# Taking each node's own loop out of the edge list on chip, in a graph layer on one core

**Profiler page.** How to read it: one execution, slowest core, us unless ns; L and a number is a source line. 1 busy time by engine, 2 the same in 40 slices (tenths; PEclk the granted TensorE clock), 3 DMA queues, 4 the chain that set the end, 5 groups by cost and what they waited for, 6 DMA issues and landing times.

```text
span 4061.1 us, 40868 instructions
## 1 busy us (share of the span) xinstructions
PE 1707.0 (42%) x10770; PEld 1554.7 (38%) x10770; DVE 2950.1 (73%) x4884; ACT 1241.3 (31%) x2269; POOL 3053.7 (75%) x3229
## 2 busy tenths in 40 slices
PE   3144444434444444444435444444444434444444
PEld 2133443434333334343434433343343434343333
DVE  2067777777777777787778777777777777777777
ACT  0123233333323333332323323333332333333332
POOL 7777777777777777777777777777777777777776
PEclk6566666667666676666666766676666667666666
DMA  8455555555556565555556555565555555556554
GB/s 244 119 169 173 171 171 172 172 171 171 176 166 178 165 179 172 171 172 171 172 171 174 174 169 174 169 179 174 171 172 171 171 171 171 175 168 178 165 179 119
DMA packets 347127, 695.47 MB, mean 171 GB/s; under 512 B 128517, under 2 KB 216875, under 8 KB 346639
## 3 DMA queue, kind: packets, MB, share of 16 engines
q0 software_dynamic: 152352, 413.02, 36.0%
q10 hardware_dynamic: 44965, 214.31, 15.5%
q1 hardware_dynamic: 149578, 65.51, 6.1%
HBM read 667.32 MB, written 31.64 MB: 172 GB/s over the span
## 4 chain that ended last, share of the span: by engine, by line
POOL 64%; issue 22%; DVE 6%; DMA 5%; PE 2%; ACT 0%; POOLq 0%; DVEq 0%; ACTq 0%
POOL arena L580 61%; DMA arena<-table,src_at 5%; POOL held_x L568 3%; PE ps_sum L608 2%; DVE ps_z L746 1%; DVE diff L752 1%; DVE logit L760 1%; DVE hot_en L765 1%; DVE scaled_x L775 1%; PE ps_z L591 0%; PE ps_sum L599 0%; ACT ps_log L673 0%; POOLq L575 0%; DVE square L728 0%; DVE rstd L730 0%
## 5 line engine op out<-in xcount | busy, mean ns | idle before, releaser
L580 POOL DMA_INDIRECT arena<-table,src_at x3076 | 2913.9, 947 | 937.4 <-issue 924.9
L608 PE MATMUL ps_sum<-scaled_x,hot_en 128*128 128x130 f32 x6446 | 1205.4, 360 | 446.4 <-DVE scaled_x L775 436.8
L608 PEld LDWEIGHTS ps_sum<-scaled_x,hot_en 128*128 128x128 f32 x6446 | 1135.1, 270 | 510.3 <-issue 510.2
L746 DVE TENSOR_TENSOR ps_z<-ps_z,arena 128x896 f32<-128x896 f32 x440 | 483.0, 1098 | 776.5 <-DMA arena<-table,src_at 769.1
L673 ACT ACTIVATE ps_log<-logit,b_col 128x7 f32<-128x7 f32 x461 | 124.5, 270 | 2556.6 <-DVE logit L760 2521.7
L599 PE MATMUL ps_sum<-sums,carry_sel 128*128 128x130 f32 x228 | 88.0, 489 | 1305.5 <-DVE sums L781 1305.5
L599 PEld LDWEIGHTS ps_sum<-sums,carry_sel 128*128 128x128 f32 x228 | 57.1, 311 | 1328.0 <-issue 1328.0
L775 DVE TENSOR_TENSOR scaled_x<-arena,ps_log 128x896 f32<-128x896 f32 x440 | 478.0, 1086 | 110.3 <-ACT ps_log L673 109.6
L591 PE MATMUL ps_z<-parts,hot_ne 126*128 126x128 bf16 x3223 | 333.0, 259 | 491.9 <-DVE diff L752 454.9
L752 DVE SCALAR_TENSOR_TENSOR diff<-ps_z,w_rows 128x896 f32<-128x896 f32 x461 | 502.5, 1090 | 15.8
L765 DVE TENSOR_TENSOR hot_en<-ps_log,rel 128x896 f32<-128x896 f32 x461 | 497.4, 1079 | 0.0
(11 more groups left out here) (86 smaller groups left out, 881.3 us busy)
## 6 DMA issues: line engine op xcount, KB each, us to landing
dst_rows<-in_dst ACTq DMA_DIRECT2D x230, 882.0 KB
arena<-table,src_at POOLq DMA_INDIRECT x3076
parts<-parts_of SPq DMA_DIRECT2D x461, 31.5 KB
parts_of<-stage SPq DMA_DIRECT2D x115, 96.0 KB
winT<-in_x_cols SPq DMA_DIRECT2D x115, 64.0 KB
window<-in_x SPq DMA_DIRECT2D x115, 64.0 KB
out<-yout SPq DMA_DIRECT2D x115, 64.0 KB
arena<-in_x_turned SPq DMA_DIRECT2D x25, 250.0 KB, 11.2
```

What stands on the lines that cost most here:

```text
L580: nc.gpsimd.indirect_dma_start(gath[:, slot_of(g) + t, :], None, table, ids)\
L608: last = nc.tensor.matmul(ps_sum[:, 0:SW], hot_en[:, b, t, :], scaled_x[:, b, t, :], start=(g == 0 and t == 0), stop=(stop and t == tiles_ ...
L746: v.tensor_tensor(ps_z[b][:, 0:n, :], ps_z[b][:, 0:n, :], u, ALU.subtract).then_inc(z_read, 1)
```

**Old kernel.**

| What | Value |
| --- | --- |
| time, median of 3 runs | 4058.33 us (4058.28 to 4058.95) |
| the profiled execution's own time, and its span | 4063.02 us, 4061.1 us |
| GpSimd (POOL) busy | 3053.7 us, 75% |
| VectorE (DVE) busy | 2950.1 us, 73% |
| TensorE (PE) busy, and its weight loads | 1707.0 us, 42%; 1554.7 us, 38% |
| ScalarE (ACT) busy | 1241.3 us, 31% |
| mean granted TensorE clock | 0.667 |
| HBM traffic over the span | 172 GB/s |
| chain that ended last | POOL 64%, issue 22%, DVE 6%, DMA 5%, PE 2% |

**Computes.**

```python
# x: 12500 x 128 float32; src, dst: 412500 edges, sorted by dst (stable).
# 200000 random edges, their reverses, and one loop (i, i) for each node,
# which the stable sort leaves at the end of its node's edges.
theta = x[dst] - x[src]
w = sigmoid(relu(theta @ W1 + b1) @ W2 + b2)
agg = segment_sum(w * theta, dst)
indeg = segment_sum(ones, dst)
out = layernorm(x + agg + indeg * (x @ W4 + b4))
```

**Patch.** The edge list is cut into chunks of 3686 listed edges (3660 where the chunk's first batch is a held one), of which VectorE strikes loops out on chip. Each chunk's list lies in one partition; an edge is a loop of its node where the next edge has another dst. Every kept edge is moved left by the number of loops before it, in seven passes (by 1, 2, 4, ... 64, as the bits of its count say), and the first 3584 are kept. Src and the place in the window travel in one word. The lists are then turned by TensorE into the column form that the gathers read, and split; the row form goes through HBM to ScalarE's one-hots. Held batches keep their loops in place, with their entry set to a value that meets no node. A node's in-degree starts at one for its loop.

From the sizes: 412500 edges make 112 chunks (21 of 3660, 91 of 3686) and a tail of 214 edges, so 449 batches in place of 461. Tiles gathered from the table are 112 * 28 + 2 - 147 = 2991, before 3223 - 147 = 3076. The held batches stay 147 tiles.

Sums of even and odd chunks go to two PSUM banks, and each chunk's sums begin at zero with its first matmul; the carry's matmul now stands behind the chunk's second batch and accumulates. The rest of each bank takes the window's product, which is now read on VectorE a batch earlier.

```diff
+EVERY = 5
 EARLY = 3
+FULL = CHUNK + 102
+PART = CHUNK - BATCH + 76
+BITS = 7
+FIELD = 256
+NONE = FIELD - 1
+HELD_ROW = 96
+ROWS_AT = HELD - 5
...
-        self.chunks = edges // CHUNK
+        self.starts = [0]
+        while edges - self.starts[-1] >= self.length(len(self.starts) - 1):
+            self.starts.append(self.starts[-1] + self.length(len(self.starts) - 1))
+        self.chunks = len(self.starts) - 1
         self.batches = self.chunks * NB
...
+        self.left = edges - self.starts[-1]
+        assert 0 < self.left <= 2 * P
+        self.tail_tiles = -(-self.left // P)
+        self.held_chunks = [c for c in range(self.chunks) if self.is_held(c)]
+        assert len(self.held_chunks) == HELD
+        others = [c for c in range(self.chunks) if not self.is_held(c)]
+        self.tail_row = len(others)
+        assert self.tail_row < HELD_ROW
+        self.row = {c: HELD_ROW + h for h, c in enumerate(self.held_chunks)}
+        self.row.update({c: n for n, c in enumerate(others)})
+        self.rows = HELD_ROW + HELD
+        self.tiles = self.rows * K
...
-        self.held = [(h + 1) * self.batches // (HELD + 1) for h in range(HELD)]
-        assert min(b - a for a, b in zip([0] + self.held, self.held)) > PAIRS * STEPS and self.groups > 16
+        self.held = [c * NB for c in self.held_chunks]
+        assert min(b - a for a, b in zip([0] + self.held, self.held)) >= PAIRS * STEPS and self.groups > 16
...
+    @staticmethod
+    def is_held(c):
+        return c % EVERY == EVERY - 1 and c // EVERY < HELD
+
+    @staticmethod
+    def length(c):
+        return BATCH + PART if Sizes.is_held(c) else FULL
...
+        def row_and_place(g):
+            return (z.tail_row, 0) if g == z.batches else (z.row[g // NB], g % NB)
+
+        def near_no(g):
+            r, j = row_and_place(g)
+            return r * NB + j
+
+        def first_tile(g):
+            r, j = row_and_place(g)
+            return r * K + j * BT
...
+        def place_rows(dve):
+
             v = nc.vector
-            dve.wait_ge(dst_in, 16)
-            dve.wait_ge(base_ready, 4)
-            lo = z.chunks * K
-            v.tensor_tensor(by_chunk(rel, K), by_chunk(dst_at, K), spread_over(ps_base, z.chunks, K), ALU.subtract)
-            v.tensor_tensor(rel[:, lo:z.tiles], dst_at[:, lo:z.tiles],
-                            base_i[:, last_chunk:z.chunks].to_broadcast([P, z.tiles - lo]), ALU.subtract)\
-                .then_inc(rel_ready, 1)
-            dve.wait_ge(rel_ready, 1)
+            link = Chain(dve, rows_link, 0)
+            v.memset(extremes[:, :], 0.0)
+            v.memset(none[:, :], NONE)
+            v.tensor_scalar(is_tail[:, :], row_no[:, :], float(z.tail_row), None, ALU.is_equal)
+            link(v.tensor_scalar(row_end[:, :], row_no[:, :], float(HELD_ROW), float(BATCH + PART - FULL),
+                                 ALU.is_ge, ALU.mult))
+            link(v.tensor_scalar(row_end[:, :], row_end[:, :], float(FULL), None, ALU.add))
+            link(v.scalar_tensor_tensor(row_end[:, :], is_tail[:, :], float(z.left - FULL), row_end[:, :],
+                                        ALU.mult, ALU.add))
+            v.tensor_scalar(row_cap[:, :], is_tail[:, :], float(z.tail_tiles * P - CHUNK), float(CHUNK),
+                            ALU.mult, ALU.add)
+            link(v.tensor_scalar(row_last[:, :], is_tail[:, :], P - 1.0, None, ALU.add))
+
+            dve.wait_ge(rows_in, 16 * 2)
+            v.tensor_scalar(row_base[0:R, :], row_dst[0:R, 0:1], z.last_base, None, ALU.min)
+            v.tensor_copy(row_first[0:HELD_ROW, :], row_dst[0:HELD_ROW, 0:1])
+            v.tensor_copy(row_first[held_rows, :], row_dst[held_rows, BATCH:BATCH + 1])
+            v.tensor_tensor(work_f[0:R, :], row_src[0:R, :], row_dst[0:R, 0:W], ALU.not_equal)
+            link(v.tensor_tensor(keep[0:R, :], row_dst[0:R, 1:W + 1], row_dst[0:R, 0:W], ALU.is_equal))
+            link(v.scalar_tensor_tensor(work_f[0:R, :], keep[0:R, :], 0.0, work_f[0:R, :], ALU.is_equal, ALU.mult))
+            link(v.tensor_reduce(extremes[0:R, 0:1], work_f[0:R, :], AX.X, ALU.max))
+            link(v.tensor_tensor(work_f[0:R, :], row_dst[0:R, 1:W + 1], row_dst[0:R, 0:W], ALU.subtract))
+            v.tensor_reduce(extremes[0:R, 1:2], work_f[0:R, :], AX.X, ALU.max)
+            link(v.tensor_reduce(extremes[0:R, 2:3], work_f[0:R, :], AX.X, ALU.min))
+            v.tensor_tensor(row_gap[0:R, :], row_first[0:R, :], row_base[0:R, :], ALU.subtract)
+            v.tensor_tensor(extremes[0:R, 5:6], row_dst[0:R, W:W + 1], row_base[0:R, :], ALU.subtract)
+            v.scalar_tensor_tensor(row_end[0:R, :], row_end[0:R, :], row_first[0:R, :], row_dst[0:R, W:W + 1],
+                                   ALU.add, ALU.subtract)
+            link(v.tensor_scalar(held_field[held_rows, :], row_dst[held_rows, 0:BATCH], row_base[held_rows, :], None,
+                                 ALU.subtract))
+            v.tensor_scalar(held_ends[held_rows, :], row_dst[held_rows, 0:2 * (BATCH - 1):BATCH - 1],
+                            row_base[held_rows, :], None, ALU.subtract)
+            v.tensor_scalar(work[held_rows, 0:BATCH], keep[held_rows, 0:BATCH], -float(NONE), float(NONE),
+                            ALU.mult, ALU.add)
+            link(v.tensor_tensor(extremes[0:R, 3:4], row_end[0:R, :], row_cap[0:R, :], ALU.subtract))
+            link(v.tensor_tensor(held_field[held_rows, :], held_field[held_rows, :], work[held_rows, 0:BATCH], ALU.max))
+            link(v.scalar_tensor_tensor(work_f[0:R, :], row_src[0:R, :], float(FIELD), row_dst[0:R, 0:W],
+                                        ALU.mult, ALU.add))
+            link(v.scalar_tensor_tensor(loops_out[0:R, :], work_f[0:R, :], row_first[0:R, :], keep[0:R, :],
+                                        ALU.subtract, ALU.mult))
+            v.memset(loops_out[held_rows, 0:BATCH], 0).then_inc(rows_read, 1)
+            dve.wait_ge(rows_read, 1)
+
+            for bit in range(BITS):
+                by = 1 << bit
+                link(v.tensor_scalar(work[0:R, by:W], loops_out[0:R, by:W], by, None, ALU.bitwise_and))
...
+            link(v.tensor_scalar(loops_out[0:R, 0:CHUNK], loops_out[0:R, 0:CHUNK], row_gap[0:R, :], None, ALU.add))
...
+            v.tensor_copy(turn_rows[0:R, :], loops_out[0:R, 0:CHUNK]).then_inc(turn_rows_ready, 1)
+            dve.wait_ge(turn_rows_ready, 1)
+            v.tensor_copy(rel_lin[0:R, :], work[0:R, 0:CHUNK]).then_inc(rel_lin_ready, 1)
+            dve.wait_ge(rel_lin_ready, 1)
+
+        TURNS = K // GT
+
+        def take_lists(dve):
+            v = nc.vector
+            to = src_at.rearrange("p (r t) -> p t r", t=K)
+            for n in range(TURNS):
+                dve.wait_ge(lists_turned, n + 1)
+                v.tensor_copy(to[:, n * GT:(n + 1) * GT, :],
+                              ps_turn[n % 4][:, 0:GT * R].rearrange("p (t r) -> p t r", t=GT))\
+                    .then_inc(lists_copied, 1)
+            dve.wait_ge(lists_copied, TURNS)
+            link = Chain(dve, lists_chain, 0)
+            fields = turn_rows[:, 0:z.tiles].bitcast(I32)
+            link(v.tensor_scalar(fields, src_at, NONE, None, ALU.bitwise_and))
+            link(v.tensor_scalar(src_at, src_at, 8, None, ALU.logical_shift_right))
+            v.tensor_copy(rel, fields).then_inc(lists_ready, 1)
+            dve.wait_ge(lists_ready, 1)
...
+            sp.dma_start(row_src[0:z.rows, :], src_rows).then_inc(rows_in, 16)
+            sp.dma_start(row_dst[0:z.rows, :], dst_rows_in).then_inc(rows_in, 16)
...
         def windows_gpsimd(pool):
             for h, g in enumerate(z.held):
-                if h <= EARLY:
-                    pool.wait_ge(src_in[h], 16 if h < EARLY else 16 * (EARLY + 1))
+                if h in (0, EARLY):
+                    pool.wait_ge(held_src_in[h // EARLY], 16)
+                    pool.sem_inc(pool_gate, 1)
+                if h == SRC_AT:
+                    pool.wait_ge(rows_read, 1)
                     pool.sem_inc(pool_gate, 1)
                 if h in PACE:
                     pool.wait_ge(turned, PACE[h])
                     pool.sem_inc(pool_gate, 1)
                 for t in range(BT):
-                    ids = bass.IndirectOffsetOnAxis(ap=src_at[:, g * BT + t:g * BT + t + 1], axis=0)
+                    ids = bass.IndirectOffsetOnAxis(ap=held_at[:, h * BT + t:h * BT + t + 1], axis=0)
                     nc.gpsimd.indirect_dma_start(held_x[:, h * BT + t, :], None, x, ids).then_inc(held_in, 16)
             wait_for_table(pool)
             pool.wait_ge(judged, 1)
+            pool.wait_ge(rel_of_out, 16)
+            pool.wait_ge(lists_ready, 1)
             pool.sem_inc(pool_gate, 1)
             for n, g in enumerate(ringed):
                 if n >= RB:
@@ -576,7 +749,8 @@
                 if n >= 2:
                     pool.wait_ge(z_ready, ringed[n - 2] + 1)
                 for t in range(tiles_of(g)):
```

(88 more changed lines are left out.)

243 lines of the change are left out of this document (141 added, 102 removed).

**Outcome.** Change in run time: -1.1%.

| | before | changed |
| --- | --- | --- |
| time, median | 4058.37 us (4058.28 to 4058.95, 4 runs) | 4015.07 us (4014.32 to 4015.44, 4 runs) |
| profiled execution's own time, and its span | 4063.02 us, 4061.1 us | 4015.06 us, 4013.3 us |
| GpSimd busy in held gathers (147) | 139.3 us, mean 947 ns | 203.5 us, mean 1385 ns |
| first table gather starts | 194.1 us | 254.7 us |
| last table gather starts | 4044.2 us | 3994.7 us |

The ratio is 0.9893, with a 95% interval of 0.9876 to 0.9910. The time lies above the stated range of 3946 to 3984 us.

The account below looks back on a forecast made before the run. The prediction took GpSimd's table gathers as the bound: 4058 us before, less 106 us for 85 fewer gathers, plus 5 us for an overrun or slowed held gathers, gives 3957 us; range 3946 to 3984 us.

Parts of the forecast that it names:

- the ring: GpSimd's stretch of table gathers, first at 194.1 us to last at 4044.2 us: 85 fewer at 1.252 us, saving 106 us.
- What bounds the kernel: GpSimd issuing 3076 table gathers, 1.252 us apiece; only 12.5 us of its idle waits for VectorE or TensorE.
- The length of the new work on VectorE: First stage: roughly 127 us of passes and small operations, lists standing at about 167 us, turned at 175.
- it most likely hides: First stage: VectorE's added list work fits beside GpSimd's held gathers, busy until 194.1 us, so most likely costs no time.
- held gathers slowed by VectorE's new kind of work: First stage, GpSimd: slowing beside the added VectorE operations, sharing one 5 us allowance with an overrun.
- an overrun: First stage: VectorE's added list work ending after the held gathers; shares one 5 us allowance with slowed held gathers.
- the old list's passes: VectorE's first-stage passes before the change, 39.54 to about 61 us; 3.51 us per 3220 columns, the rate for new ones.
- a new chain that ends late or copies at half rate: Range's upper side: first-stage pre-pass ending some 30 us late, as with predicated copies at half rate, 28 us more.
- The moved carry: The later carry of the chunk sums, claimed to lie off GpSimd's gather path; no time was counted for it.

**Why the prediction was wrong.**

**The main cause.** The change gave back in the first stage more than half of what it saved in the ring: the first gather from the table started at 254.7 us in place of 194.1. The new work on VectorE held back GpSimd's held gathers, which took 1385 ns each in the mean in place of 947. With the seven passes' masks and the inputs of the checks moved to PSUM, so that no operation of a whole row had two inputs in SBUF, the same change took 0.9758 of the kernel before (3970.3 us beside 4069.2), while as made it took 0.9892 in the same set of runs (4025.0 us).

**What bounds the kernel, and the gain in the ring: right.** The prediction counted gathers on GpSimd, 85 fewer at 1.252 us, 106 us. The stretch from the first to the last table gather fell from 3850.1 to 3740.0 us, by 110.1; 106 of it are the gathers, and 3 their mean busy time, 946 ns in place of 947, which wanders by as much between traces of one kernel (946 and 949 ns for the changed one).

**The length of the new work on VectorE: right enough.** The prediction had 127 us of it from 39.5 us on, and 8 more for the turning, with the lists ready at 175 us: 135 us in all. It began at 28.7 us, as the rows landed earlier, and the lists stood at 144.5, after 116 us. The predicated copies ran at nearly the common rate (4.25 us for 3685 columns), the masks and casts at about twice that rate (2.15 us). The lists were 110 us early.

**The step that failed: "GpSimd is busy with the held gathers until 194.1 us, so it most likely hides", with 5 us allowed "for held gathers slowed by VectorE's new kind of work".** The end of the held gathers was taken as fixed, and the work beside them as free as long as it was shorter. The term measured 60.6 us in place of 5. The hint was in the kernel before: its long operations on VectorE, in the ring as in the old list's passes, were reductions or read one side from PSUM, none had two long inputs in SBUF, and the gathers beside them took 0.95 us. Only short operations had two, among them one of 460 columns (0.64 us) at 5.92 us, and the gather that began beside it, at 6.15 us, and ran on beside two at double rate, took 1.23 us, the longest of that kernel. The usual 0.95 us was carried over to gathers beside operations of another kind. Held back were the seven gathers beside the seven passes (36.3 us too long), six beside comparisons and packing with two inputs in SBUF (17.3 us), and eight beside short operations, casts and others at double rate (some 11 us).

**That it is VectorE's access and not traffic** is shown by three kernels. In the first, operations added to the kernel before, without a byte of traffic, stretched a gather from 0.94 to 2.7 to 2.9 us if both inputs lay in SBUF or the operation ran at double rate, and not at all if an input came from PSUM. Without the passes the ring started 36.4 us earlier. With the passes all there, but their masks in PSUM, it started 36.2 us earlier, though VectorE had more to do.

**The range** reached to 3984 us for a new chain that ends late or copies at half rate. Both were priced as VectorE's delay of the lists, which never happened; the way in which the time was lost, through GpSimd, was named, and given 5 us together with an overrun. Priced by its bound it would have been wide: some 100 us of VectorE's work lay beside the gathers.

**The moved carry: right that it gives nothing.** Put back ahead of the chunk's first batch, the kernel took 0.9892 of the one before, against 0.9893. Moving it took away a wait of some 11 us at each chunk's start from TensorE, and GpSimd had not been waiting for TensorE: its waits for other engines in the ring were 12.5 us in all before and 5.4 us after, and as none is longer than 0.3 us, the usual gap between two gathers, even these cost nothing. What the two banks do by themselves wasn't tried.

**Open.** Some 5 us of late start are left in the best version, beside short double-rate operations. Whether keeping such operations out of the first stage wholly would return them wasn't tried. With two casts moved to ScalarE the two gathers beside them took 3.1 us less, but others more, and a pause among the held gathers grew by 1.6 us for a reason that no run shows, so that the start came only 0.4 us earlier.

**What to carry to other kernels.**

Where GpSimd issues gathers that take their indices from SBUF and sets the end, idle time of VectorE beside it is not free for every kind of work: look at the inputs first. Give each long operation at most one input from SBUF and take the other from PSUM, or write PSUM to stay off the double rate, even if it makes VectorE's work longer. Here 36 us came back with the masks in PSUM, for 16 us more of VectorE's time, and 19 us more with copies of the inputs there, for another 10. And when work is added beside the bounding engine, price what it does to that engine's own operations, not only whether it ends in time.

**What the runs showed of the hardware that had not been expected.**

A gather's row in the trace hides such a hold: it shows "issue" ahead of it and a longer duration (0.94 to 6.24 us), never a wait, so only its duration gives it away. A gather beside operations with two SBUF inputs in a row ended about 0.8 us after one of them had ended, while the next ran (2.7 to 2.9 us each); beside a pass that mixes such an operation with a double-rate one it lasted through both (6.0 to 6.2 us). That fits a gather that reads early and writes late, two-input operations holding only the reading and double-rate ones both, but no run takes this apart.

The later carry lowered TensorE's granted clock. With the carry ahead the mean was 0.670, and a matmul of the sums took 360 ns in the mean; with it behind the second batch the mean was 0.627 and the matmul 407 ns. With the carry ahead TensorE stood still for 11 us and then worked through two batches in one piece. The granted clock was 0.50 (1.2 GHz) over the first batch, from 2016 to 2020.5 us, 0.77 over the second, in which seven tiles took 2.29 us in place of 3.24, and 1.00 (2.4 GHz) in the 2.2 us behind it. With the carry behind, it was 0.50 over the batch shown, which took 3.37 us. The Trainium skill (TensorE: Matmul & The Clock Gate, Part 1: The HAM clock gate) says that idling throttles the clock and activity releases it; the rows agree. That the more even spread of TensorE's work is what lowers the mean is read from this stretch alone. It cost nothing here, as TensorE was not on the path.
